# Group norm's scale and residual in two wide passes, and a constant epsilon, in an sLSTM stage

## The edit

ScalarE's logarithm takes epsilon as a constant in place of a per-partition tile. VectorE multiplies all four centred heads at once by the reciprocal deviations, spread over the 64 features of each head, into an SBUF tile `yn`, and adds the layer's input in a second pass. TensorE's up-projection waits for the first of the two passes, and the transposes of `after_cell` for the second (of the step before).

```diff
                 transposes(FD, D, h, ht_ready)
+                reach(pe, xm_done, j)
                 transposes(CV, D, xm[:, (j - 1) % MRING], xmt_ready)
...
                 pe.wait_ge(xmt_copied, j + 1)
-                pe.wait_ge(xm_done, j + 1)
+                pe.wait_ge(yn_done, j + 1)
                 feed_up(UPG, 0).then_inc(g_done, 1)
...
-                nc.scalar.activation(lrs[:], variances, ACT.Ln, bias=eps[:]).then_inc(log_rstd_done, 1)
+                nc.scalar.activation(lrs[:], variances, ACT.Ln, bias=EPS).then_inc(log_rstd_done, 1)
...
                 dve.wait_ge(cen_ready, j + 1)
-                for r in range(2):
-                    for n in range(HALF):
-                        at = slice(r * P + n * DH, r * P + n * DH + DH)
-                        add = nc.vector.scalar_tensor_tensor(out=xm[:, j % MRING, at], in0=bank[:, UPG + r, UP + n * DH:UP + n * DH + DH],
-                                                             scalar=rs[:, 2 * n + r:2 * n + r + 1], in1=xr[:, (j - 3) % XRING, at],
-                                                             op0=ALU.mult, op1=ALU.add)
-                add.then_inc(xm_done, 1)
+                nc.vector.tensor_tensor(yn[:].rearrange("p (r n d) -> p r n d", r=2, n=HALF),
+                                        bank[:, UPG:UPG + 2, UP:UP + P].rearrange("p r (n d) -> p r n d", n=HALF),
+                                        rs.rearrange("p (n r) -> p r n", n=HALF)[:, :, :, None].broadcast_to([P, 2, HALF, DH]),
+                                        ALU.mult).then_inc(yn_done, 1)
+                dve.wait_ge(yn_done, j + 1)
+                nc.vector.tensor_tensor(xm[:, j % MRING], yn[:], xr[:, (j - 3) % XRING, :], ALU.add).then_inc(xm_done, 1)
```

## What the kernel has to compute

```python
for l in range(4):                                  # first stage: four layers, x is (32, 256, 256)
    x = x + slstm_layer(ln(x, ln1_w[l]), ...)       # a scan over 256 tokens, 4 heads of 64 features
    x = x + ffn(ln(x, ln2_w[l]), ff_up[l], ff_down[l])
...
def slstm_layer(xn, ...):                           # its end: group norm of each head
    ...
    y = (y - mean(y)) * rsqrt(var(y) + 1e-5) * gnw
...
# then cross attention (16 heads) with a context, and a gated, quantised feed-forward
```

## Baseline

| what | value |
|---|---|
| median of 3 runs | 3659.48 us (3659.18 to 3664.34) |
| the profiled execution | 3659.03 us, span 3657.3 us |
| busy, whole span | PE 3537.8 us (97%), DVE 3376.8 (92%), ACT 3049.9 (83%), POOL 2178.4 (60%) |
| the same instruction one step on (L534) | 1500.02 and 1507.50 us |
| ACT log_rstd L386, rstd L388, from 400 to 2000 us | x213 each, mean 308 ns and 210 ns |
| DVE after_cell L534, from 400 to 2000 us | x852, mean 271 ns |
| PE up-projection L299, whole span | idle before it 4.9 us, ended by DVE after_cell |
| ACT L390 idle until PE banks L273, 400 to 2000 us | 5.4 us, 23 times |

### One profiled run, no edit

One profiled execution on the slowest core, in us unless ns is written; L12 is line 12 of the kernel. 1 busy time (PEld: TensorE's weight loads), 2 busy tenths in 40 slices (PEclk: granted clock), 3 DMA queues, 4 the chain that ended last, 5 costly groups with the idle time before them and its releaser, 6 DMA issues. The chain is left out here.

```text
span 3657.3 us, 168844 instructions
## 1 busy us (share of the span) xinstructions
PE 3537.8 (97%) x71457; PEld 2324.8 (64%) x71489; DVE 3376.8 (92%) x9520; ACT 3049.9 (83%) x6636; POOL 2178.4 (60%) x2395
## 2 busy tenths in 40 slices
PE   5999999999999999999999978999999999999997
PEld 3666666666666666666666645666666666666664
DVE  8999999999999999999999988898898888888986
ACT  4999999999999999999999965777776777767765
POOL 3777777777777777777777736444444444444442
PEclk9999999999999999999999988999999999999998
DMA  2000222101000100011000100000000000000000
GB/s 83 25 26 26 57 60 55 26 26 26 25 26 26 27 25 26 25 27 26 25 26 25 27 27 10 25 25 28 31 26 25 25 25 25 25 25 25 25 16 10
DMA packets 99981, 104.36 MB, mean 29 GB/s; under 512 B 17296, under 2 KB 95004, under 8 KB 98728
## 3 DMA queue, kind: packets, MB, share of 16 engines
q1 hardware_dynamic: 99224, 93.56, 8.9%
HBM read 48.52 MB, written 17.53 MB: 18 GB/s over the span
## 5 line engine op out<-in xcount | busy, mean ns | idle before, releaser
L572 POOL TENSOR_TENSOR conv_products<-normed_features,conv_taps_by_token 128x256 f32<-128x256 f32 (+1 forms) x837 | 757.2, 919 | 599.9 <-ACT normed_features L355 419.7
L780 POOL TENSOR_TENSOR exps_of_both_halves<-scores 128x256 f32<-128x256 f32 x512 | 424.7, 852 | 582.5 <-ACT scores L1036 577.1
L299 PE MATMUL banks<-up_centred,after_cell_features 128*32 128x336 f32 x8928 | 684.1, 446 | 4.9 <-DVE after_cell L534 4.9
L299 PEld LDWEIGHTS banks<-up_centred,after_cell_features 128*32 128x32 f32 x8928 | 302.3, 109 | 300.9 <-issue 244.3
L306 PE MATMUL banks<-down,hidden_features 112*32 112x256 f32 x6696 | 421.0, 383 | 0.3 <-DVE growth L518 0.3
L1036 ACT ACTIVATE scores<-scores 128x512 f32<-128x512 f32 x512 | 305.8, 627 | 76.2 <-DVE scores L1184 72.8
L394 ACT ACT_TABLE_LOAD x279 | 358.0, 1283 | 5.0
L373 ACT ACT_TABLE_LOAD x279 | 358.0, 1283 | 4.9
L585 POOL TENSOR_TENSOR conv_partial_sums<-conv_products,conv_partial_sums 128x512 f32<-128x512 f32 x279 | 358.8, 1286 | 0.0
L1184 DVE SCALAR_TENSOR_TENSOR scores<-banks,score_top 128x512 f32<-128x512 f32 x512 | 328.0, 682 | 26.4 <-PE banks L866 26.1
L273 PE MATMUL banks<-recurrent_weights,h_features 64*32 64x256 f32 x8928 | 313.8, 380 | 0.0
(11 more groups left out here) (221 smaller groups left out, 9781.0 us busy)
## 6 DMA issues: line engine op xcount, KB each, us to landing
layer_inputs<-layer_outputs SPq DMA_DIRECT2D x279, 96.0 KB, 2.0
layer_inputs<-in_x SPq DMA_DIRECT2D x280, 32.0 KB, 1.7
x_scratch<-layer_outputs SPq DMA_DIRECT2D x279, 32.0 KB, 2.1
x_tokens<-in_x SPq DMA_DIRECT2D x32, 256.0 KB, 3.0
context_features<-in_ctx SPq DMA_DIRECT2D x32, 256.0 KB, 3.7
layers_out<-x_scratch SPq DMA_DIRECT2D x32, 256.0 KB, 2.8
out<-result SPq DMA_DIRECT2D x64, 128.0 KB, 1.8
up_centred<-in_ff_up SPq DMA_DIRECT2D x1, 2688.0 KB
```

The source lines that it names most:

```text
L299: mm = nc.tensor.matmul(bank[group(l), b, 0:UP], xmt[:, n, group(l)], up[:, l, n, at:at + UP], start=n == 0, stop=n == HALF - 1, skip_grou ...
L572: return nc.gpsimd.tensor_tensor(prod[:, i:i + n], xnt[:, j % NRING].rearrange("p n t -> p (n t)")[:, None, :].broadcast_to([P, n, HALF * ...
L780: nc.gpsimd.tensor_tensor(psum[:, i % RING, :], pr[:, i % RING, 0:S], pr[:, i % RING, S:2 * S], ALU.add).then_inc(halves_added, 1)
```

## Expected

The prediction took a ring over TensorE, VectorE and ScalarE to bound each of the first stage's 279 steps. ScalarE 0, VectorE 0 and TensorE 0 to -5 us gave 3657 us, range 3630 to 3670.

## On the chip

Change in run time: +0.54%.

The changed kernel takes 3682.13 us in the median of 4 runs (3676.29 to 3685.13), the kernel before 3661.02 us in 4 (3659.18 to 3664.34): the ratio is 1.0054, with an interval of 1.0042 to 1.0066. It is slower by 0.5%, about 21 us. I had forecast 3657 us, all but no change, with 3670 as the upper end.

What follows compares the result with a forecast made beforehand.

Steps and rivals of the forecast that it cites:

- The addition fits in that slack: VectorE before the cell update (L485): 0.02 to 0.05 us added per step fits in 0.11 us or more waiting for tanh.
- the VectorE term: First stage, VectorE: two dependent passes take 0.79 to 0.82 us against 0.77 for four small ones; 0 us on the total.
- the path that closes a step: First-stage ring: recurrent matmuls, ScalarE's gate exponential and tanh, VectorE's cell update, TensorE's transposes; neither edited place lies in it.
- The strongest way to slower: Broadcast scale or second pass exceeds the slack at L485; 0.06 us in every step gives 3676 us; slower had chance 0.17.
- The ScalarE term: First stage, ScalarE's logarithm: about 0.10 us saved per step, 28 us over the stage, becomes waiting for recurrent matmuls; 0 us.
- The TensorE term: TensorE's up-projection, released some 0.4 us earlier after the first pass, had waited only 4.9 us in all; 0 to -5 us.

## Review

### Why the prediction was wrong

**The main cause.** The second of the two new passes reads both inputs from SBUF, and such a VectorE instruction doesn't run beside a GpSimd instruction here: it ends 0.28 to 0.30 us after the GpSimd instruction that it meets (246 of 251 passes). Mostly it slips in ahead of GpSimd's sum of 512 columns, by some 0.19 us. In 24 of 245 steps GpSimd was first; the pass then took 1.04 to 1.55 us in place of 0.51, and the step 8.63 us in place of 7.48. That is 27.6 us, against 9.5 us of middling delays that the kernel before had. With the same two passes and the intermediate kept in PSUM the kernel took 3662.15 us, against 3662.01 before the change; with it in SBUF, and the up-projection waiting for the second pass in both, 3679.48.

**"The addition fits in that slack", the VectorE term.** This is the step that failed. The prediction took it that what the two passes add to VectorE's work disappears in idle time ahead of the next cell update. I priced the second pass by the distance between other VectorE passes, 0.33 to 0.36 us, and looked at the neighbours on VectorE alone. The first pass behaved: 0.45 us to the next start. The second held VectorE for 0.43 us in an ordinary step, so the pair took 0.88 us where I had 0.79 to 0.82 and the old four 0.77. The decay logit, which I hadn't touched in the sum, took 0.51 us and not 0.44, since the delayed GpSimd sum ended later. All this was still nearly hidden: an ordinary step grew by 0.010 us, while the distance from the last statistics (L551) to the next cell update shrank from 0.47 to 0.34 us in the median, so the slack was there and was used up. What I left out was the tail, about one step in ten with 1.15 us more. I had also said that neither edited place lies on the path that closes a step; in the long steps the second pass does: between 400 and 2000 us ScalarE's tanh waited 21 times for VectorE's work behind that pass, 18.3 us in all, where it had waited 10 times and 3.0 us before the change.

**The reason was in the trace of before.** Its decay logit, with two SBUF inputs, ended 0.28 us after GpSimd's sum in the median, and its normalisation of the input (L528), one SBUF input and one SBUF output, ended 0.15 us after GpSimd's instruction and went from 406 to 995 ns. So two SBUF inputs are not the only form that is held. The four old per-head instructions each read PSUM and one SBUF tile, and ran unchanged beside GpSimd, 0.85 us in the median for the four. I had not asked the trace what GpSimd was doing under the new pass.

**The strongest way to slower** that I named was a cost above the slack in every step, 3676 us. The direction was right and the figure not far from the 3682.13 measured, but it isn't what happened: the loss came in 24 big pieces, and that the figure was near is luck.

**The ScalarE term, no gain from the constant epsilon,** held. The logarithm fell from 308 to 218 ns, and with this edit alone the kernel took 3663.17 us, ratio 1.0005 (0.9996 to 1.0014): ScalarE's idle time before the exponential of the gate grew from 22.7 to 40.1 us in 213 steps. The Trainium skill gives 93 ns for each per-partition pointer operand of an activation, in "ScalarE: Activation LUTs", section "What ACT_TABLE_LOAD costs"; the 90 ns here agree.

**The TensorE term, 0 to -5 us from the earlier release,** is not told apart from nothing: with the up-projection waiting for the second pass the kernel took 3679.48 us (3675.76 to 3683.87), with it waiting for the first 3682.13 (3676.29 to 3685.13).

**What begins the long steps** can be read from the trace of the changed kernel. In 22 of the 24, VectorE's first statistics waited 0.21 to 0.85 us for the transfer of the layer's input, which took 3.5 to 4.15 us in place of 2.03. In 20 of them the late normalisation was then held by one GpSimd instruction, to 0.57 us or more, and in all of them the second pass by the next. The kernel before had such late transfers too, and they made 12 of its 14 steps of 8.0 us; the exclusion turned that delay of 0.5 us into one of 1.15.

**What stays open** is why those transfers took longer, as they were issued at the usual point of the step, and whether the change makes them more frequent. In profiles of one execution each, three kernels whose second pass reads SBUF had 24, 19 and 17 long steps; two with the old residual had 14 and 20 steps of about 8.0 us, and the one with the intermediate in PSUM had 14. In the other two long steps, in which the pass took 1.55 us, VectorE had stood idle for 0.28 us before the second piece of its cell update; why is open as well.

### What to carry to other kernels

Before an operand of a VectorE instruction moves from PSUM to SBUF, look at what GpSimd runs under it: a pass with two SBUF inputs should be priced with the longest GpSimd instruction that it can meet, not with its own length. Ask too what a late transfer does to the order: the gap was safe in an ordinary step, and a transfer that came 1.5 to 2.1 us late closed it. A gap of 0.19 us that holds in nine steps of ten still loses the tenth, so look at the longest instance of an instruction and at the spread of the steps, beside their mean. Where PSUM has room, an intermediate that VectorE writes and reads again can stay there.

### What the runs showed of the hardware

- A 256-column fp32 pass took 424 ns with PSUM as one input, in all 279 steps (423 to 426), and 424 to 1546 ns with both in SBUF.
- The exclusion works both ways: GpSimd's sum of 512 columns took 1.28 us when it was first and 1.46 us behind the pass, and its mean rose from 1286 to 1453 ns, a delay that reached the next two-input pass of VectorE.
- A normalisation with one SBUF input and an SBUF output, 406 ns alone, was held too: it ended 0.15 us after GpSimd's instruction and took up to 995 ns.
- A 96 KB transfer issued in every step landed in 2.03 us in the median; in 22 of the 24 long steps of the changed kernel it took 3.5 to 4.15 us.
- Two shorter GpSimd instructions in place of one bounded the worst wait (1010 ns in place of 1546), yet made the kernel slower, 3688.58 us in one run, because the longer pair met another pass in nearly every step.
